# Re-laying and block-transposing the attention probabilities beside TensorE, in a gated cross-attention layer

**Trace summary.** One profiled execution on the slowest core, in us unless ns is written; L12 is line 12 of the kernel. 1 busy time (PEld: TensorE's weight loads), 2 busy tenths in 40 slices (PEclk: granted clock), 3 DMA queues, 4 the chain that ended last, 5 costly groups with the idle time before them and its releaser, 6 DMA issues.

```text
span 281.3 us, 6413 instructions
## 1 busy us (share of the span) xinstructions
PE 275.7 (98%) x2061; PEld 269.9 (96%) x2061; DVE 185.9 (66%) x667; ACT 134.9 (48%) x304; POOL 51.9 (18%) x120
## 2 busy tenths in 40 slices
PE   6999999999999999999999999999999999999995
PEld 6998999999999999999999999999999999999994
DVE  0788587494584864946748558476475677777774
ACT  1666286344434534445335343453347565555540
POOL 1021076110101101101011010110050242222221
PEclk9999999999999999999999999999999999999999
DMA  7980000000000000000000000000000000000012
GB/s 197 370 265 3 0 2 1 2 1 3 0 0 2 0 0 0 0 0 0 0 0 0 0 0 0 0 1 0 0 0 2 0 3 37 37 37 37 37 38 77
DMA packets 7215, 8.14 MB, mean 29 GB/s; under 512 B 3670, under 2 KB 5536, under 8 KB 6944
## 3 DMA queue, kind: packets, MB, share of 16 engines
q1 hardware_dynamic: 6656, 7.95, 8.4%
q10 hardware_dynamic: 544, 0.00, 0.1%
HBM read 5.85 MB, written 2.10 MB: 28 GB/s over the span
## 4 chain that ended last, share of the span: by engine, by line
PE 97%; DMA 2%; issue 0%; DVE 0%; ACT 0%; SPq 0%
PE A L434 13%; PE A L436 13%; PE A L435 13%; PE S L434 12%; PE S L436 12%; PE S L435 12%; PE T L558 8%; PE T L703 2%; DMA ctx_nat<-in_ctx 2%; PE S L448 1%; PE B L682 1%; PE B L519 1%; PE T L464 1%; PE T L436 1%; PE T L435 1%; PE T L434 1%
## 5 line engine op out<-in xcount | busy, mean ns | idle before, releaser
L866 ACT ACTIVATE pT_hi<-T 128x512 fp32r<-128x512 f32 x64 | 33.1, 517 | 78.6 <-PE T L558 78.6
L434 PE MATMUL A<-VO_hi,pT_hi 128*128 128x256 f32 (+1 forms) x208 | 59.9, 288 | 0.0
L435 PE MATMUL A<-VO_lo,pT_hi 128*128 128x256 f32 (+1 forms) x208 | 58.5, 281 | 0.0
L436 PE MATMUL A<-VO_hi,pT_lo 128*128 128x256 f32 (+1 forms) x208 | 58.5, 281 | 0.0
L434 PE MATMUL S<-KQ_hi,xnT_hi 128*128 128x402 f32 (+1 forms) x128 | 47.9, 374 | 0.0
L436 PE MATMUL S<-KQ_hi,xnT_lo 128*128 128x402 f32 (+1 forms) x128 | 44.1, 345 | 0.0
L435 PE MATMUL S<-KQ_lo,xnT_hi 128*128 128x402 f32 (+1 forms) x128 | 44.0, 344 | 0.0
L1090 DVE TENSOR_TENSOR pT_lo<-T,pT_hi 128x512 fp32r<-128x512 f32 x64 | 37.2, 581 | 6.0 <-ACT pT_hi L866 5.0
L1074 DVE CUSTOM_DVE_ANT_0 probs<-S,key_bias 128x402 f32<-128x402 f32 x64 | 36.5, 570 | 4.2 <-PE S L436 3.0
L435 PEld LDWEIGHTS A<-VO_lo,pT_hi 128*128 128x128 f32 (+1 forms) x208 | 39.3, 189 | 0.0
L436 PEld LDWEIGHTS A<-VO_hi,pT_lo 128*128 128x128 f32 (+1 forms) x208 | 39.2, 189 | 0.0
(11 more groups left out here) (187 smaller groups left out, 597.0 us busy)
## 6 DMA issues: line engine op xcount, KB each, us to landing
X<-in_x SPq DMA_DIRECT2D x2, 1024.0 KB, 9.1
out<-X SPq DMA_DIRECT2D x7, 256.0 KB, 2.0
ctx_nat<-in_ctx SPq DMA_DIRECT2D x2, 512.0 KB, 5.9
ctx_nat<-in_ctx SPq DMA_DIRECT2D x2, 256.0 KB, 3.9
w<-in_L_ffn_W SPq DMA_DIRECT2D x1, 512.0 KB, 11.8
w<-in_L_ffn_W SPq DMA_DIRECT2D x2, 256.0 KB, 10.7
wk<-in_L_xattn_Wk SPq DMA_DIRECT2D x1, 256.0 KB, 4.8
wq<-in_L_xattn_Wq SPq DMA_DIRECT2D x1, 256.0 KB, 5.1
```

The source lines that it names most:

```text
L434: pe.matmul(dst, lhs_hi, rhs_hi, start=first, stop=False)
L435: pe.matmul(dst, lhs_hi, rhs_lo, start=False, stop=False)
L436: return pe.matmul(dst, lhs_lo, rhs_hi, start=False, stop=last)
L866: act.activation(dst, src, ACT.Copy).then_inc(s_pT_hi, 1)
```

**Old kernel.**

| | before |
|---|---|
| time, median of 3 runs | 283.72 us (282.38 to 283.83) |
| span of the profiled execution | 281.3 us |
| TensorE matmul (PE) busy | 275.7 us, 98% |
| VectorE (DVE) busy | 185.9 us, 66% |
| ScalarE (ACT) busy | 134.9 us, 48% |
| GpSimd (POOL) busy | 51.9 us, 18% |
| share of TensorE in the chain that ended last | 97% |
| VectorE low part of 512 probability columns (L1090) | 581 ns |
| GpSimd product of 512 columns (L410) | 1044 ns |
| a 256 KB load of context, issue to landing | 3.9 us |

**Task.**

```python
def xattn(x, ctx, ...):                 # x: 2048 rows of 256, ctx: 1601 rows of 256
    queries = x @ Wq.T + bq
    keys, values = ctx @ Wk.T + bk, ctx @ Wv.T + bv
    attn = softmax(queries @ keys.T / sqrt(256), axis=-1)
    return (x + attn @ values) @ Wo.T + bo

def ffn(x, Wg, bg, W1, W2):             # 8 experts of 64 hidden units, the best 2 used
    top_gates, top_idx = top_k(x @ Wg.T + bg, 2)
    top_gates = softmax(top_gates)
    h = gelu(einsum('nd,erd->enr', x, W1))
    eout = 2.0 * einsum('enr,edr->ned', h, W2)
    return sum(top_gates * take(eout, top_idx))

x = x + tanh(g_xattn) * xattn(layernorm(x), ctx_1024, ...)
x = x + tanh(g_ffn) * ffn(layernorm(x), ...)
```

**Modification.** The 13 blocks of 128 keys are now made of four slices of 32 keys each, one from each of four chunks of 416 keys, so that a block's transpose can be put together from 32x32 blocks. For each tile, after the exponentials of each half, SyncE issues eight SBUF-to-SBUF transfers (16 a tile, 32 partitions by 416 columns each) from `probs` to `relaid`. VectorE transposes `relaid` in 32x32 blocks to `turned`, in three instructions (5, 4 and 4 blocks of 128 keys). ScalarE makes `pT_hi` from it, and GpSimd makes `pT_lo`. TensorE has no transposes of the probabilities left. It weighs tile t-2 after the scores and the projection of tile t, in two PSUM banks by turns. `KQ`'s chunks are read from the transposed context in runs of 32 columns, the last `VO` and `KQ` blocks are padded to full size, and the hardware loops are written out. `turned` takes the place of the weights' landing buffers, `relaid` that of the natural context, and the second stage's `hid` and `zb` lie in `probs`.

```diff
-    FULL = KEYS // P
-    REST = KEYS - FULL * P
-    KT = FULL + 1
+    KB = -(-KEYS // P)
+    KW = KB * 32
+    KALL = 4 * KW
     KPAD = KEYS + KEYS % 2
-    CH = 402
-    CHUNKS = [(c * CH, min(CH, KPAD - c * CH)) for c in range(4)]
-    GROUPS = [range(g * 4, min(g * 4 + 4, KT)) for g in range(4)]
-    HALF = 2 * CH
+    FULL = (KEYS - 3 * KW) // 32
+    ODD = (KEYS - 3 * KW) % 32
+    REST = 96
+    TURNS = (range(0, 5), range(5, 9), range(9, KB))
+    NT = len(TURNS)
+    GROUPS = [range(g * 4, min(g * 4 + 4, KB)) for g in range(4)]
+    CHUNKS = [(c * KW, min(KW, KPAD - c * KW)) for c in range(4)]
+    HALF = 2 * KW
...
+        def turn_part(dst, g):
+
+            blocks = TURNS[g]
+            return dst[:, blocks[0]:blocks[-1] + 1, :].rearrange("p a d -> p (a d)")
+
+        def key_chunk(w, jc, c):
+
+            n = KB if c < 3 else FULL + ODD
+            return w[:, jc, :].rearrange("p (n g i) -> p g n i", g=4, n=KB)[:, c, 0:n]
...
+            def relay(t, h):
+
+                par = t % 2
+                sp.wait_ge(s_exp, t * 2 + h + 1)
+                for g in (2 * h, 2 * h + 1):
+                    for a in range(4):
+                        sp.dma_start(relaid[32 * g:32 * g + 32, par, a, :],
+                                     probs[32 * a:32 * a + 32, par, g * KW:(g + 1) * KW]).then_inc(s_relaid[par], 16)
+
+            sp.wait_ge(s_ppad, 1)
+            for t in range(TILES):
+                if t >= 2:
+                    sp.wait_ge(s_turn, (t - 1) * NT)
+                relay(t, 0)
+                relay(t, 1)
...
+            def pT_low(t, g):
+
+                pool.wait_ge(s_pT_hi, t * NT + g + 1)
+                if t >= 1:
+                    pool.wait_ge(s_weighed, (t - 1) * NT + g + 1)
+                pool.tensor_tensor(turn_part(pT_lo, g), turn_part(turned, g), f32(turn_part(pT_hi, g)),
+                                   ALU.subtract).then_inc(s_pT_lo, 1)
...
-                    groups = -(-min(k0 + kn, KEYS) // (2 * P))
-                    pe.wait_ge(s_cT_hi, groups)
-
-                    pe.wait_ge(s_cT_lo, max(groups, (5, 6)[u] if u < 2 else 0))
+                    pe.wait_ge(s_cT_hi, 7)
+                    pe.wait_ge(s_cT_lo, 7)
                 else:
                     pe.wait_ge(s_kq_lo, u - 3)
-                if u == 3:
-                    pe.wait_ge(s_pad, 2)
+                    pe.wait_ge(s_pad, 6)
                 for jc in range(DC):
-                    mm = three(S[u % 4][:, 0:kn], wkq_hi[:, jc, fc * P:(fc + 1) * P],
-                               wkq_lo[:, jc, fc * P:(fc + 1) * P], ctxT_hi[:, jc, k0:k0 + kn],
-                               ctxT_lo[:, jc, k0:k0 + kn], jc == 0, jc == DC - 1)
+                    kh, kl = key_chunk(ctxT_hi, jc, u % 4), key_chunk(ctxT_lo, jc, u % 4)
+                    mm = three(S[u % 4][:, 0:32 * kh.shape[1]].rearrange("p (n i) -> p n i", i=32),
+                               wkq_hi[:, jc, fc * P:(fc + 1) * P], wkq_lo[:, jc, fc * P:(fc + 1) * P],
+                               kh, kl, jc == 0, jc == DC - 1)
...
-            def turn(t, par, g, first=False):
-
-                if g < 2:
-                    pe.wait_ge(s_exp, t * 2 + (g + 1))
-                if first and g < 2:
-                    pe.wait_ge(s_vo_sum, KT - 2 + g)
-                if not (first and g < 2):
-                    pe.wait_ge(s_pT_lo, t * 4 + (g - 1))
-                for n in GROUPS[g]:
-                    k, at = key_rows(n), (n % 4) * P
-                    mm = pe.transpose(T[g % 2][0:k, at:at + P], probs[:, par, n * P:n * P + k], ident[:])
-                mm.then_inc(s_pT, 1)
...
+            def project(t):
+
+                par = t % 2
+                if t >= 1:
+                    pe.wait_ge(s_resid, t)
                 for dc in range(DC):
-                    mm = three(projected(last), xnT_hi[:, par, dc, :], xnT_lo[:, par, dc, :],
+                    mm = three(T[0][:, 0:D], xnT_hi[:, par, dc, :], xnT_lo[:, par, dc, :],
                                woT_hi[:, dc, :], woT_lo[:, dc, :], dc == 0, dc == DC - 1)
-                if last:
-                    mm.then_inc(s_proj, 1)
-
-            def weigh(t, g):
-
-                pe.wait_ge(s_pT_hi, t * 4 + (g + 1))
-                pe.wait_ge(s_pT_lo, t * 4 + (g + 1))
-                for n in GROUPS[g]:
-                    k = key_rows(n)
-                    mm = three(A[:, 0:D], pT_hi[0:k, n, :], pT_lo[0:k, n, :], VO_hi[0:k, n, :],
-                               VO_lo[0:k, n, :], n == 0, n == KT - 1)
-                if g == 3:
-                    mm.then_inc(s_attn, 1)
-
-            def attend(t, par, first=False, ahead=True):
-
-                project(t, par, first)
-                if first:
-                    pe.wait_ge(s_wgT_lo, 1)
-                if ahead:
-                    transpose_xn(t + 2, par)
-                for g in range(4):
-                    if first:
-                        pe.wait_ge(s_vo_lo, GROUPS[g][-1] + 1)
-                    weigh(t, g)
+                mm.then_inc(s_proj, 1)
+
+            def weigh(t):
+
+                if t >= 2:
+                    pe.wait_ge(s_x1, t - 1)
+                for g in range(NT):
+                    pe.wait_ge(s_pT_hi, t * NT + g + 1)
+                    pe.wait_ge(s_pT_lo, (t + 1) * NT if t == TILES - 1 else t * NT + g + 1)
+                    for n in TURNS[g]:
+                        mm = three(SUM[t % 2][:, 0:D], pT_hi[:, n, :], pT_lo[:, n, :], VO_hi[:, n, :],
+                                   VO_lo[:, n, :], n == 0, n == KB - 1)
+                    mm.then_inc(s_weighed, 1)
...
+            project(0)
+            for t in range(1, TILES):
+                scores(t)
+                project(t)
+                if t + 1 < TILES:
+                    transpose_xn(t + 1, (t + 1) % 2)
+                if t == 2:
+                    pe.wait_ge(s_vo_lo, KB)
+                if t >= 2:
+                    weigh(t - 2)
...
             last = TILES - 1
-            project(last - 1, 0)
-            weigh(last - 1, 0)
-            weigh(last - 1, 1)
-            turn(last, 1, 0)
-            weigh(last - 1, 2)
             transpose_z(0, 0, first=True)
-            turn(last, 1, 1)
-            weigh(last - 1, 3)
-            turn(last, 1, 2)
-            project(last, 1, last=True)
-            turn(last, 1, 3)
+            weigh(last - 1)
             pe.wait_ge(s_w1T_hi, 2)
             pe.wait_ge(s_w1T_lo, 2)
             pe.wait_ge(s_wgT_hi, 1)
+            pe.wait_ge(s_biased, TILES * 4)
             up(0, 0, first=True)
             transpose_z(1, 1)
-            pe.wait_ge(s_x1, last)
-            weigh(last, 0)
-            weigh(last, 1)
-            pe.wait_ge(s_resid, TILES)
             up(1, 1, first=True)
             transpose_z(2, 0)
-            weigh(last, 2)
-            weigh(last, 3)
+            pe.wait_ge(s_resid, TILES)
             transpose_hidden(0, 0, first=True)
+            up(2, 0)
+            transpose_z(3, 1)
+            pe.wait_ge(s_x1, last)
+            transpose_hidden(1, 1, first=True)
+            weigh(last)
             pe.wait_ge(s_w2T_hi, 2)
             pe.wait_ge(s_w2T_lo, 2)
-
-            up(2, 0)
-            transpose_z(3, 1)
-            transpose_hidden(1, 1, first=True)
             down(0, 0, bank_free=(s_x1, TILES))
-            up(3, 1)
-            transpose_z(4, 0)
-            transpose_hidden(2, 0)
-            down(1, 1)
-            with pe.Fori(4, TILES - 3, 2) as u:
-                for h in range(2):
-                    up(u + h, h)
-                    transpose_z(u + (h + 1), 1 - h)
-                    transpose_hidden(u + (h - 1), 1 - h)
-                    down(u + (h - 2), h)
+            for u in range(3, TILES - 2):
+                up(u, u % 2)
+                transpose_z(u + 1, (u + 1) % 2)
+                transpose_hidden(u - 1, (u - 1) % 2)
+                down(u - 2, u % 2)
...
             def pT_high(t, g):
-                act.wait_ge(s_pT, t * 4 + (g + 1))
-                rows, dst, src = pT_part(pT_hi, g)
-                act.activation(dst, src, ACT.Copy).then_inc(s_pT_hi, 1)
+                act.wait_ge(s_turn, t * NT + g + 1)
+                if t >= 1:
+                    act.wait_ge(s_weighed, (t - 1) * NT + g + 1)
+                act.activation(turn_part(pT_hi, g), turn_part(turned, g), ACT.Copy).then_inc(s_pT_hi, 1)
...
+                    normalize_x(t + 1, (t + 1) % 2)
+                exponentials(t, 0)
+                exponentials(t, 1)
+                if t + 1 < TILES:
+                    xnT_high(t + 1, (t + 1) % 2)
+                for g in range(NT):
+                    pT_high(t - 1, g)
...
+            act.wait_ge(s_relaid[0], TILES // 2 * 256)
             normalize_z(0, 0)
...
-            def pT_low(t, g):
-                dve.wait_ge(s_pT_hi, t * 4 + (g + 1))
-                rows, dst, src = pT_part(pT_lo, g)
```

(185 more changed lines are left out.)

313 lines of the change are left out of this document (132 added, 181 removed).

**Predicted.** TensorE was taken to bound the kernel in the attention loop. 283.7 us less 22.7 of removed transposes, plus 1.5 in the set-up and 3 at the change to the second stage, gave 265.5 us, range 261.5 to 272.

**Effect.** New time over old: 1.0287, so slower.

The change makes the kernel slower: 291.42 us median of 4 runs (289.28 to 293.04) against 283.59 us (282.38 to 283.83), a ratio of 1.0287 with a 95% interval of 1.0256 to 1.0319. Forecast were 265.5 us. The profiled execution is the slowest of the four, the one of 293.04 us.

The account below looks back on a forecast made before the run.

Parts of the forecast that it names:

- 22.7 us of transposes taken from TensorE: Attention loop: transposing the probabilities leaves TensorE, 208 x 0.109 us, 22.7 us off the end if nothing takes its place.
- 1.5 us given back in the set-up: Set-up: the first KQ product now waits for all context transposes, costing about 1.5 us.
- 3 us at the change of stage: Change to second stage: VectorE waits for the last tile's transfers before it routes the first, about 3 us.
- 0.33 to 0.47 us an issue: SyncE, each tile: 16 transfers are issued at 0.33 to 0.47 us each.
- about 7 us: Attention tile: SyncE's issue takes about 7 us between 2.2 us to the first exponentials and 2 us to land.
- The microsecond that was to be hidden behind the weighing: Attention tile: relaid after 11.2 us, VectorE asks at about 11.4 us; a microsecond more would still be hidden.
- 5 to 8 us: SyncE, each tile: issuing the 16 transfers takes 5 to 8 us in all, beside TensorE.
- The saving itself: Attention loop: without transposes of the probabilities on TensorE, the period falls from 11.35 to about 9.9 us a tile.
- VectorE's load: Attention tile: VectorE drops the low parts and gets 1664 columns of block transposes, 2 us; its load hardly changes.
- GpSimd's low parts: Attention tile: GpSimd takes over the low parts, 3.4 us a tile, beside TensorE.
- The strongest way to be slower: Loop: transfers land in 7 us, block transposes take twice the estimate; 13 us a tile, kernel about 308 us; slower 0.05.
- The round over two tiles: Attention loop: relay, turn, low part and scores take 20 us over two tiles, 26 us in the slower case.

**Why the prediction was wrong.**

The forecast was 265.5 us: 22.7 us of transposes taken from TensorE, 1.5 us given back in the set-up and 3 us at the change of stage. The kernel took 291.4 us. Two terms failed, of about the same size. The span can be cut where VectorE has the row maximum of tile 1 and of tile 15, the last of the 16. The forecast's terms then make 51.5 us up to tile 1, 138.3 us for the loop and 73.3 us behind it (an estimate from the kernel before, where 13, 182 and 13 of the 208 transposes fall in the three parts). Measured were 52.7, 152.8 and 85.8 us, so the loop is 14.5 us over its forecast and the part behind it 12.5 us. The kernel is slower because of both: without the limit in the loop it took 280.9 us, a little less than the kernel before.

**The main cause in the loop: one engine can't issue sixteen transfers a tile fast enough.** To re-lay a tile, SyncE issues sixteen SBUF-to-SBUF transfers. Each issue took it 0.59 us, and the next began 0.633 us after it, so sixteen take 10.1 us, and with some longer issues 10.5 us on average. TensorE's own work in a tile is 10.0 us. SyncE also paused for 0.43 us a tile, mostly for a tile's exponentials, and so a tile took 10.9 us. The prediction had 0.33 to 0.47 us an issue, from loads of the kernel before, and "about 7 us" for the sixteen. That is the term that failed in the loop. Its own sum shows how: 2.2 us to the first exponentials, 7 us of issue and 2 us to land gave 11.2 us, just before VectorE would ask at 11.4. With 10.1 us of issue the same sum gives 14.3 us, and the trace has 13.7 to 15.6 us from the end of a tile's scores to its block transposes. VectorE stood waiting (1.5 to 3.5 us in most tiles, 29.5 us in all), the low part of the next tile's input stood behind its block transposes, and TensorE waited for that. The microsecond that was to be hidden behind the weighing was three.

Two runs show it. With six of the sixteen issues on ScalarE's queue, sizes and bytes unchanged, the loop took 141.7 us in place of 152.8. With the relays of all but the first two tiles left out (which spoils the output) it took 141.3 us, ten tiles in a row took 10.00 us each, and the kernel 280.9 us, 10.5 us less and 0.991 of the kernel before. Changing only VectorE's order, so that the next tile's low part stands ahead of the block transposes, left the time at 292.3 us: the loop took 149.0 us, and SyncE issued nearly without a pause, 10.7 us a tile. So it isn't the order there. The runs without the issue limit leave some 3 us of the loop's 14.5 to other things, of which the fill of the pipeline, below, is one.

The prediction compared the chain of one tile with when VectorE asks, found it tight, and let a microsecond be hidden. It didn't set the sum of issues of a tile beside the period as a bound of its own, though its "5 to 8 us" was near enough to 9.9 to deserve it.

The gain of two queues was the issue time alone: the transfers landed in 1.9 and 2.0 us, as on one queue (1.9 us). The Trainium skill's page "DMA: Bandwidth & Descriptors", section "Rules for kernel authors", says that spreading DMAs over SyncE, ScalarE and GpSimd doesn't help bandwidth and "only saves sequencer issue time". The trace agrees. The same page of the Trainium skill, section "Anatomy of one DMA", on transfers issued by GpSimd, gives about 2.0 us of fixed time a transfer; the 52 KB relays landed in 1.9 us, but SyncE issued them, and no run here issues from GpSimd.

**The saving itself was right.** The tile was forecast at 9.9 us and took 10.00 us without relays, against 11.35 before. VectorE's load stayed as forecast (2.03 us of block transposes a tile, forecast 2.0). GpSimd's low parts took 4.1 us a tile, forecast 3.4, off the path.

**The change of stage failed as badly: 3 us forecast, 14.1 us measured**, and 14.2 even without relays. The same six gaps of TensorE stood there without them (2.69, 1.92, 1.17, 1.54, 1.17 and 0.67 us), so the issue rate is not what made them. The 3 us were for VectorE waiting for the last tile's transfers before it routes the first tile of the second stage. About 2.6 us of the 14.1 is work only moved there by weighing two tiles behind: one more weighing (39 matmuls at 0.12 us, 4.7 us) less 13 transposes (1.4 us) and a projection (0.7 us). Another 9.2 us is new idle time of TensorE: it has 9.64 us behind the cut at tile 15 where it had 0.45. The other 2.3 us are longer busy times, up to 1.5 of them in one stretch at half the clock. The gaps stand where engines wait in the order in which their work is written. The first transpose of the second stage waits for a ScalarE that must first see a weighing end and load a table (2.69 us); then the second stage's low parts stand on VectorE behind tile 15's block transposes and last low parts. Moving only the first transpose gained nothing measurable (292.0 us), since the next wait, for tile 15's relays, took over. Re-ordering the stage change on all three engines, on top of the split issues and the moved transpose, brought 281.8 us down to 279.0 us. Some 10 us of the stage change remain over the kernel before, and no run shows how much of that is tile 15's own chain: that part stays open.

**What wasn't counted: the fill of the pipeline.** In the first step no tile is ready to be weighed, and TensorE waits 3.10 us for the normalized input; the kernel before had work there. The set-up was near its forecast: 1.3 us longer in this execution, 1.5 forecast, and between 0.1 us shorter and 1.3 us longer in the seven other changed kernels.

**The clock's part is not settled.** Behind the set-up, TensorE's granted clock stood at 1.2 instead of 2.4 GHz in three stretches of 3.41 us, where the profile of the kernel before lists none. Two began inside a gap of 3.10 or 2.69 us, one 1.1 us behind a gap of 1.88 us (start:end us, length, busy time of TensorE and the other engines, granted clock as 0.50, share and GB/s of the transfers):

```profile
55.26:58.67 3.41, 2.92 (x9) 2.81 (x10) 0.74 (x2) 2.10 (x4) 2.77 (x3) 0.50 0.33 78
167.90:171.30 3.40, 3.40 (x12) 3.22 (x11) 1.82 (x8) 0.00 (x0) 3.23 (x4) 0.50 0.33 80
212.28:215.70 3.42, 3.04 (x14) 3.04 (x15) 0.70 (x3) 1.20 (x3) 2.77 (x5) 0.50 0.34 81
```

Busy for 9.4 us in them, TensorE lost at most half of that, 4.7 us. A fourth such stretch, in the set-up at 7.5 us, is no loss against the kernel before, which ran at the lower clock until some 9.3 us. Its clock line doesn't show that, but its durations do: its first eight transposes, at 5.8 us, took 1.94 us, those of the kernel after, at 5.3 us, 1.06 us. And time did not follow the clock: one execution of the changed kernel had a mean granted clock of 0.999 and took 291.28 us, another 0.982 and 289.28 us. Filling two of the gaps with matmuls of constants moved the stretches and gained nothing (292.6 us).

The account of the profiled execution: TensorE was idle for 24.7 us in place of 1.9, 22.8 us more, which eats the 22.7 us of removed transposes by itself. Its busy time fell by 12.9 us and not by 22.7. Of the 9.8 us between, at most 4.7 are the clock; the rest goes with slower restarts behind gaps and matmuls beside the relays (10.14 to 10.23 us of busy time a tile, 10.00 without relays, 9.93 before when its 13 transposes are taken off), which no run tells apart. These 9.8 us are nearly the 10 us by which the span grew.

**The strongest way to be slower, as put**, was late landing (7 us) and block transposes of twice the estimate, at a chance of 0.05. Neither came; relays landed in 1.9 us. The round over two tiles was long, 21.8 us for 20, for another reason, the issue.

**What to carry to other kernels.**

When work is moved off a saturated engine onto transfers, multiply the number of transfers in a round by the issue time of one such transfer, and set it beside the round as a bound of its own, like an engine's busy time; here 16 x 0.633 us met a round of 10.0 us. Take the issue time from transfers of the same kind if any run has them, and leave room where it comes from others. And read the first and the last rounds apart from the loop: a deeper pipeline has nothing to do in its first step and hands its work to the next stage, where each engine's written order decides whether the wait of one tile blocks another's.

**What the runs showed that was not expected.**

- The issue of a 52 KB SBUF-to-SBUF transfer of 32 partitions took SyncE 0.59 us (0.51 to 1.80), and ScalarE 0.65 us on average, while the 256 KB store of 128 partitions in the kernel before took 0.33 us. No run tells what in the transfer makes the difference, or whether fewer and larger relays would be cheaper to issue. Eight of the 256 issues took over 1 us.
- The kernels with gaps spread more from run to run: the changed kernel took 289.3 to 293.0 us, the kernel before, nearly without gaps, 282.1 to 284.0 us in all its runs. The mean granted clock doesn't order the runs: the changed kernel took 289.28 us at 0.982, 291.28 us at 0.999, 291.56 and 293.04 us at 0.976.
- Relays of 13.6 MB in all (256 of 32 rows of 1664 B), with the DMA engines busy for a third of the loop, cost the loop nothing that shows beyond their issue: 141.7 us with them on two queues, 141.3 us without those of tiles 2 to 15.
